# Values quantised beside the routing, its norms and pair sums and the query row copies on GpSimd

## The chip, the cores and the metric

One core of one Trainium2 chip runs the whole program. The metric is device time in microseconds, median of the runs. Engines: PE (TensorE), DVE (VectorE), ACT (ScalarE), POOL (GpSimd), SP (SyncE, which only issues DMAs here).

## The reference, cut to what matters

2048 tokens of 256 channels (16 tiles of 128 tokens) pass two layers. In short:

```python
x = x + wkv(layernorm(x), ctx)                       # stage a, a recurrence
q = layernorm(x) @ Wq                                # stage b, product keys: 4 heads, 2 halves
s1, i1 = top_k(sim1, 8); s2, i2 = top_k(sim2, 8)     # of 128 keys each
final, pk = top_k(s1[..., :, None] + s2[..., None, :], 8)   # 64 pair sums
x = x + sum(silu(x_norm . e_down[idx]) * relu(final) * e_up[idx])
q = fq_sym(layernorm(x) @ Wq + bq, per row and head) # stage c, attention, 16 heads of 16
k = fq_sym(ctx @ Wk + bk, per row and head)
v = fq_sym(ctx @ Wv + bv, per head channel, over ALL 2048 tokens)
x = x + fq_unsigned(softmax(q k^T)) v @ Wp + bp
x = x + experts(layernorm(x))                        # stage d
```

`fq_sym` finds the largest magnitude, scales to 127, rounds, and scales back. The values v depend on ctx alone, not on x.

## The kernel before, in words

The four stages are written one behind the other, each as one or more blocks. Within a block each engine runs its own list of instructions in order, and only semaphores tie them together; at a block's end all engines meet. What an engine does and in which order is written out by hand.

**Stage a** also computes the values (`vT`, channels x tokens) and SP writes them to the DRAM tensor `values`.

**Stage b, first block (routing).** After the norm statistics, DVE normalises tile i (`norm_tile`, L88, three tiles before the first score and then one per tile), PE turns it (L97), ACT copies it to `xnT` (L412), PE multiplies it by the mixed keys into `psS` (L498, two buffers). DVE then takes the 8 largest of each of the 8 groups (L431, L434), adds the pair sums (L437) and takes the 8 largest sums per head (L442, L445). After 16 tiles DVE works out the chosen experts' numbers (L449 to L482), while PE and ACT run the 16 `products` of the first 512 tokens (L341, L350). The second block (not changed) spreads and applies the experts and makes the keys.

**Stage c, first block (projection).** DVE normalises, PE turns and projects (`project`, L934), DVE adds the bias (L899), finds the scale of each head (L901 to L904) and rounds to `q_int` (L908). ACT copies `q_int` three times side by side to `qrows` (`query_rows`, L833), PE turns these rows (`rows_of`, L925), ACT moves them to `staged` (`store_rows`, L826) and SP to DRAM. ACT first scales `wq` and `bq` by 0.25. Between the tiles DVE also quantises the values, read back from DRAM: largest (L863), scale, round (L870), subtract (L873), scale `wp` (L878); PE turns them in the second half (L944) and DVE copies them to `values` (L912). At the block's end SP waits for all query rows and loads the second half of the first pair's queries (L779).

**Stage c, second block (attention).** POOL fills `vh` with zeros, loads the values of two pairs of heads and the negative scales `sq` (L1117); DVE takes the scores from PSUM with that scale (L1218), POOL makes the offset (L1122), ACT the exponentials (L1186). 256 (head, tile) steps follow.

## Time and profile before

| | us |
|---|---|
| median of 3 runs (1827.32 to 1827.95) | 1827.61 |
| the profiled execution's own time | 1828.31 |
| its span, first to last instruction | 1826.4 |
| busy: PE / DVE / ACT / POOL | 1491.3 / 1336.2 / 864.5 / 363.8 |
| mean granted TensorE clock, share of full | 0.940 |

The rows below give times in us from the start of the span. A timeline row reads: start, length, engine, line, instruction, out<-in, shape, count, and in brackets how long the engine was idle before it and what ended that. A busy share says little by itself; what counts is which engine the others wait for in each stretch.

### The profile page before, as it was taken

What the parts mean: (1) busy time and instruction counts of PE and PEld (TensorE: products, weight loads), DVE (VectorE), ACT (ScalarE), POOL (GpSimd) and SP (SyncE); (2) the same over time, 40 slices, a digit from 0 to 9 for tenths busy, and PEclk for the clock granted to TensorE, in tenths of its full rate; (3) what the DMA queues carried; (4) which work ended last, traced back from release to release, by engine and by line L of the source; (5) the groups of instructions that cost most, each with busy time, mean ns of one, the idle gap of its engine ahead of it and who ended that gap; (6) DMA issues with size and microseconds to landing.
All of it is one profiled execution on the core that took longest, in us unless ns stands there. A gap on an engine that the chain in (4) does not pass through costs nothing. (4 is left out here: it accounts for less than half of the span.)

```text
span 1826.4 us, 34445 instructions
## 1 busy us (share of the span) xinstructions
PE 1491.3 (82%) x11492; PEld 988.5 (54%) x11492; DVE 1336.2 (73%) x2990; ACT 864.5 (47%) x1383; POOL 363.8 (20%) x604
## 2 busy tenths in 40 slices
PE   3476988999755888888788888878999499999990
PEld 2232456767643455555455554546655377777770
DVE  7889778777856999999899999997552133333336
ACT  5300211121026899989889898982211122222220
POOL 0000013222311311111111111110047333333330
PEclk9689999999978899999999999999799799999995
DMA  3120199000024999999999999994022599999987
GB/s 115 50 89 1 26 310 91 13 18 18 19 84 104 164 178 186 174 191 179 182 161 188 178 185 187 172 163 94 1 88 98 167 299 300 295 296 300 297 253 238
DMA packets 563419, 280.93 MB, mean 154 GB/s; under 512 B 469153, under 2 KB 538674, under 8 KB 562130
## 3 DMA queue, kind: packets, MB, share of 16 engines
q1 hardware_dynamic: 535362, 248.20, 63.2%
q0 software_dynamic: 8976, 24.65, 3.5%
q10 hardware_dynamic: 18944, 6.29, 1.6%
q8 instruction: 81, 1.33, 0.3%
q14 instruction: 56, 0.46, 0.1%
HBM read 120.35 MB, written 58.06 MB: 98 GB/s over the span
## 5 line engine op out<-in xcount | busy, mean ns | idle before, releaser
L1218 DVE TENSOR_SCALAR_CACHE_REDUCE c_scores<-c_psS,c_sq 128x1024 f32<-128x1024 f32 x256 | 313.2, 1279 | 20.1 <-POOL c_sq L1117 11.0
L1218 DVE TENSOR_SCALAR_CACHE_REDUCE ctxT<-c_psS,c_sq 128x1024 f32<-128x1024 f32 x256 | 313.7, 1277 | 4.8 <-PE c_psS L1027 3.4
L1027 PE MATMUL c_psS<-c_kh,c_qh 48*128 48x512 bf16 x1024 | 201.4, 395 | 116.8 <-DVE c_scores L1218 61.6
L1186 ACT ACTIVATE c_counts<-c_scores,c_row 128x2048 int16<-128x2048 f32 x128 | 255.6, 1997 | 20.8 <-DMA c_countsD<-c_counts 15.6
L1186 ACT ACTIVATE c_counts<-ctxT,c_row 128x2048 int16<-128x2048 f32 x128 | 255.7, 1997 | 12.0 <-DMA c_countsD<-c_counts 8.8
L1054 PE MATMUL c_psO<-c_countsD,c_vh 128*32 128x128 f16 x3072 | 214.3, 220 | 0.0
L1758 DVE TENSOR_TENSOR d_b_hidden<-d_b_gate,d_psH 128x128 f32<-128x128 f32 x123 | 35.6, 289 | 236.8 <-ACT d_b_gate L1737 236.8
L1694 PE MATMUL d_psH<-d_colsT,d_wide 128*128 128x128 f32 x1476 | 184.9, 275 | 0.0
L1054 PEld LDWEIGHTS c_psO<-c_countsD,c_vh 128*32 128x32 f16 x3072 | 183.4, 97 | 0.0
L1122 POOL TENSOR_SCALAR c_row<-c_row 128x1 f32<-128x1 f32 x256 | 73.9, 289 | 548.8 <-DVE c_scores L1218 281.6
L1694 PEld LDWEIGHTS d_psH<-d_colsT,d_wide 128*128 128x128 f32 x1476 | 172.9, 188 | 0.7 <-issue 0.3
L1027 PEld LDWEIGHTS c_psS<-c_kh,c_qh 48*128 48x128 bf16 x1024 | 48.4, 93 | 219.2 <-DVE c_scores L1218 103.4
L1664 POOL DMA_INDIRECT sorted_y<-d_rows_out,d_rows_in x123 | 117.7, 957 | 236.3 <-DVE d_rows_out L1766 234.8
L717 PE MATMUL b_psO<-pk_up,buffer 128*128 128x256 f32 x512 | 117.1, 388 | 8.3 <-DVE resid L648 8.3
L1729 ACT ACTIVATE d_colsT<-d_psX 128x256 f32<-128x256 f32 x123 | 47.2, 384 | 149.8 <-PE d_psX L1684 149.8
L717 PEld LDWEIGHTS b_psO<-pk_up,buffer 128*128 128x128 f32 x512 | 99.0, 195 | 30.0 <-DVE buffer L643 12.8
L341 PE MATMUL b_psD<-xnT,pk_downT 128*128 128x512 f32 x256 | 113.4, 597 | 1.7 <-PEq L384 1.7
L1037 PE MATMUL c_psP<-ident,c_counts 128*128 128x128 f32 x512 | 113.5, 304 | 0.0
L1054 PE MATMUL c_psO<-c_countsT,c_vh 128*32 128x128 f16 x1024 | 103.3, 222 | 8.8 <-DMA c_countsD<-c_counts 8.8
L1194 ACT ACTIVATE c_countsT<-c_psP 128x256 int32<-128x256 int32 x256 | 97.1, 380 | 25.9 <-PE c_psP L1037 21.7
L350 ACT ACTIVATE pk_act<-b_psD 128x512 f32<-128x512 f32 x64 | 38.2, 597 | 136.9 <-PE b_psD L341 136.9
L1736 ACT ACTIVATE d_b_gate<-d_psH 128x128 f32<-128x128 f32 x123 | 34.2, 278 | 119.7 <-PE d_psH L1694 119.7
(249 smaller groups left out, 2294.0 us busy)
## 6 DMA issues: line engine op xcount, KB each, us to landing
d_wide<-in_wide_d SPq DMA_DIRECT2D x123, 496.0 KB, 4.0
d_rows_in<-sorted_x SPq DMA_DIRECT2D x123, 130.0 KB, 4.4
sorted_x<-zeros SPq DMA_DIRECT2D x1, 15744.0 KB, 61.8
ctxT<-sorted_y SPq DMA_DIRECT2D x16, 512.0 KB, 5.1
d_rest<-in_rest_d SPq DMA_DIRECT2D x123, 48.0 KB, 3.8
c_qh<-c_qT SPq DMA_DIRECT2D x14, 384.0 KB, 5.1
keys<-pk_packed ACTq DMA_DIRECT2D x16, 256.0 KB, 2.9
c_qT<-c_staged SPq DMA_DIRECT2D x16, 256.0 KB, 2.8
```

Of the source, the lines that this page charges most:

```text
L341: last = nc.tensor.matmul(psD[:, n % 2, :], downT[:, c, r * P:(r + 1) * P], xnT[:, c, blk * BLK:(blk + 1) * BLK], start=(c == 0), stop=(c ...
L717: last = nc.tensor.matmul(psO[:, 0:DIM], hid[:, r, :], up[:, r, :], start=(r == 0), stop=(r == PK_ROWS - 1))
L1027: nc.tensor.matmul(psS[:, half, r * BLK:(r + 1) * BLK], qh[rows, q, u, i * P:(i + 1) * P], kh[rows, q, u, half * BLK:(half + 1) * BLK], st ...
L1037: last = nc.tensor.transpose(psP[:, j % 2, c, :], pairs[:, c * P:(c + 1) * P], ident[:, :])
L1054: last = nc.tensor.matmul(psO[rows, bank, t0:t0 + P], vh[:, q, c // 2, c % 2, u, :], turned.bitcast(F16), start=(c == 0), stop=(c == TILES ...
L1122: nc.gpsimd.tensor_scalar(r[:, 2:3], r[:, 0:1], r[:, 1:2], LN255, ALU.min, ALU.add).then_inc(s["bias_ready"], 1)
L1186: nc.scalar.activation(counts[:, j % RING, :], score_row(j), ACT.Exp, bias=row[:, j % RING, 2:3], scale=-1.0, accum_out=sums[:, q, place:p ...
L1194: nc.scalar.activation(countsT[:, j % RING, :, :, :].rearrange("p c k z -> p (c k z)").bitcast(I32), psP[:, j % 2, 0:PAIRED, :].rearrange( ...
L1218: nc.vector.tensor_scalar(score_row(j)[:, half * HALFW:(half + 1) * HALFW], psS[:, half, :], sq[:, q, 1, i, u:u + 1], None, ALU.mult, ALU. ...
L1664: nc.gpsimd.indirect_dma_start(out=expert_rows, out_offset=bass.IndirectOffsetOnAxis(ap=rows_in[:, x, TAG:TAG + 1].bitcast(U32), axis=0), ...
L1694: last = nc.tensor.matmul(psH[0:width, x % 2, k * P:(k + 1) * P], w_up(x, c, k * P, width), colsT[:, x % 2, c, :], start=(c == 0), stop=(c ...
L1729: nc.scalar.activation(colsT[:, x % 2, :, :], psX[:, x % 2, 0:DIM].rearrange("p (c t) -> p c t", c=CH), ACT.Copy).then_inc(s["x_back"], 1)
```

## The change

**Routing.** `norm_tile` and the pair sums are POOL instructions now. POOL normalises four tiles before the first pair sum, and stays three tiles ahead. DVE takes the largest pairs one tile later (`largest_pairs(i - 1)` behind `largest_keys(i)`), and `sums` has two buffers. The values are loaded at the block's start; DVE finds their scales once, behind tile 2; POOL rounds them in eight parts of 512 columns beside tiles 3 to 10; PE turns two tiles of values behind each score from tile 8 on (into `psD`), ACT copies them to `v_turned`, and SP writes that to a new DRAM tensor. PE waits for the last copy before the `products`.

**Projection.** All work on values is gone from it; SP loads the turned values. `wq` and `bq` aren't scaled by 0.25 any more; instead the scale's floor is 4e-8 and `sq` gets the factor -0.25 in one instruction. PE waits for `wq` only at the first `project`. The copies to `qrows` run on POOL, which also zeroes `vh` here. The last query loads (`q_late`) move from the end of this block to the start of attention's list on SP.

**Attention.** POOL makes `sq` before `vh`, and scales `wp` there; nothing else changes.

```diff
@@ stage_product_keys @@
+            def norm(i):
+                if i >= 4:
+                    pool.wait_ge(s["transposed"], tiles_done + i - 3)
+                nc.gpsimd.tensor_scalar(xn[:, i % 4, :], resid[:, i, :], mv[:, i, 0:1], work[:, 2, i:i + 1],
+                                        ALU.subtract, ALU.mult).then_inc(s["normed"], 1)
+            def pair_sums(i):
+                pool.wait_ge(s["scores_used"], i + 1)
+                pair = top_v[:, i % 2, :, :].rearrange("p (h z) k -> p h z k", z=2)
+                nc.gpsimd.tensor_tensor(sums[:, i % 2, :, :, :],
+                                        pair[:, :, 0, :].unsqueeze(3).to_broadcast([P, PK_HEADS, PK_TOP, PK_TOP]),
...
+            def round_values(k, c):
+                part = slice(k * BLK, (k + 1) * BLK)
+                pool.wait_ge(s["v_scaled"], 1)
+                link(nc.gpsimd.tensor_scalar(v_raw[:, c, part], v_raw[:, c, part], v_scale[:, c, 2:3], ROUND, ALU.mult, ALU.add))
+                nc.gpsimd.tensor_scalar(v_int[:, c, part], v_raw[:, c, part], ROUND, None, ALU.subtract).then_inc(s["v_ready"], 1)
+            pool.wait_ge(s["rstd_ready"], 1)
+            for i in range(NORMED_AHEAD):
+                norm(i)
+            for i in range(TILES):
+                if i + NORMED_AHEAD < TILES:
+                    norm(i + NORMED_AHEAD)
+                if V_SCALED_AT <= i < V_SCALED_AT + CH * BLKS:
+                    round_values((i - V_SCALED_AT) // CH, (i - V_SCALED_AT) % CH)
+                pair_sums(i)
...
+            for i in range(TILES):
+                largest_keys(i)
+                if i:
+                    largest_pairs(i - 1)
+                if i == V_SCALED_AT - 1:
+                    value_scales()
+            link(largest_pairs(TILES - 1))
...
+                if j >= V_TURNED_AT:
+                    for v in range(2 * (j - V_TURNED_AT), 2 * (j - V_TURNED_AT + 1)):
+                        turn_values(v)
             pe.wait_ge(s["wide_in"], 32)
+            pe.wait_ge(s["v_back"], TILES)
...
@@ stage_attention, first block @@
-            for slot in range(STAGED):
-                sp.wait_ge(s[f"rows_out{slot}"], TILES // STAGED * 16)
-            for r in range(2):
-                load_queries(sp, 0, r, slice(TOKENS // 2, TOKENS), "q_late")
...
+            link(nc.gpsimd.memset(vh[:, :, :, :, :, :], 0.0))
+            for i in range(TILES):
+                pool.wait_ge(s["quantised"], i + 1)
+                if i >= 2:
+                    pool.wait_ge(s["rows_tr"], i - 1)
+                nc.gpsimd.tensor_copy(qrows[:, i % 2, :, 0:K3].rearrange("p h (j d) -> p h j d", j=3),
+                                      q_int[:, i % 2, :, :].unsqueeze(2).to_broadcast([P, HEADS, 3, HD])).then_inc(s["q_rows"], 1)
...
-            nc.scalar.activation(wq[:, :, :], wq[:, :, :], ACT.Copy, scale=0.25).then_inc(s["w_scaled"], 1)
-                if i:
-                    query_rows(i - 1, act)
-            pe.wait_ge(s["w_in"], 32)
-            pe.wait_ge(s["w_scaled"], 1)
+                if i == 0:
+                    pe.wait_ge(s["w_in"], 32)
@@ stage_attention, second block @@
+                nc.gpsimd.tensor_scalar(sq[:, q, :, :], q_scale[:, :, pair * 2:pair * 2 + 2], -0.25, None, ALU.mult).then_inc(s["scale_ready"], 1)
-            nc.gpsimd.memset(vh[:, :, :, :, :, :], 0.0).then_inc(s["pool_chain"], 1)
```

How the lists move. DVE in the routing, from the statistics' last step; before (xn is the normalised tile, pk_top_v/pk_top_i the keys' largest, pk_sums the pair sums, pk_best their largest):

```order
L76 TENSOR_TENSOR work<-work 128x16
L88 TENSOR_SCALAR xn<-resid,mv,work 128x256 x3
L431 MAX pk_top_v<-b_psS 128x8 x8
L434 MAX_INDEX pk_top_i<-pk_top_v,b_psS 128x8 x8
L437 TENSOR_TENSOR pk_sums<-pk_top_v 128x256
L442 MAX pk_best<-pk_sums 128x8 x4
L445 MAX_INDEX pk_best_i<-pk_best,pk_sums 128x8 x4
L88 TENSOR_SCALAR xn<-resid,mv,work 128x256
L431 MAX pk_top_v<-b_psS 128x8 x8
L434 MAX_INDEX pk_top_i<-pk_top_v,b_psS 128x8 x8
L437 TENSOR_TENSOR pk_sums<-pk_top_v 128x256
L442 MAX pk_best<-pk_sums 128x8 x4
```

and now, from the first tile's key indices on:

```order
L488 MAX_INDEX pk_top_i<-pk_top_v,b_psS 128x8 x8
L485 MAX pk_top_v<-b_psS 128x8 x8
L488 MAX_INDEX pk_top_i<-pk_top_v,b_psS 128x8 x8
L495 MAX pk_best<-pk_sums 128x8 x4
L498 MAX_INDEX pk_best_i<-pk_best,pk_sums 128x8 x4
L485 MAX pk_top_v<-b_psS 128x8 x8
L488 MAX_INDEX pk_top_i<-pk_top_v,b_psS 128x8 x8
L495 MAX pk_best<-pk_sums 128x8 x4
L498 MAX_INDEX pk_best_i<-pk_best,pk_sums 128x8 x4
L504 TENSOR_REDUCE v_scale<-pk_v_raw 128x1 x2
L506 TENSOR_SCALAR v_scale<-v_scale 128x2
L507 RECIPROCAL v_scale<-v_scale 128x2
```

The norm and the pair sums are gone from DVE's list, the pairs' largest stand one tile later, and instructions on the values' scales stand behind tile 2 (two reductions, a scale and a reciprocal). POOL's list in the same place, which was empty before, from the first norm:

```order
L427 TENSOR_SCALAR xn<-resid,mv,work 128x256 x4
L434 TENSOR_TENSOR pk_sums<-pk_top_v 128x256
L427 TENSOR_SCALAR xn<-resid,mv,work 128x256
L434 TENSOR_TENSOR pk_sums<-pk_top_v 128x256
L427 TENSOR_SCALAR xn<-resid,mv,work 128x256
L434 TENSOR_TENSOR pk_sums<-pk_top_v 128x256
L427 TENSOR_SCALAR xn<-resid,mv,work 128x256
L441 TENSOR_SCALAR pk_v_raw<-pk_v_raw,v_scale 128x512
L442 TENSOR_SCALAR pk_v_int<-pk_v_raw 128x512
L434 TENSOR_TENSOR pk_sums<-pk_top_v 128x256
L427 TENSOR_SCALAR xn<-resid,mv,work 128x256
```

Eight such groups with the two roundings stand beside tiles 3 to 10. In the projection, the steady part of ACT's list before (c_psT holds turned norms, c_qrows the tripled rows, c_psR the turned rows):

```order
L844 ACTIVATE xnT<-c_psT 128x2x128
L833 ACTIVATE c_qrows<-c_q_int 128x16x48
L826 ACTIVATE c_staged<-c_psR 128x1024
L844 ACTIVATE xnT<-c_psT 128x2x128
L833 ACTIVATE c_qrows<-c_q_int 128x16x48
L826 ACTIVATE c_staged<-c_psR 128x1024
L844 ACTIVATE xnT<-c_psT 128x2x128
```

and now:

```order
L920 ACTIVATE xnT<-c_psT 128x2x128 x4
L913 ACTIVATE c_staged<-c_psR 128x1024
L920 ACTIVATE xnT<-c_psT 128x2x128
L913 ACTIVATE c_staged<-c_psR 128x1024
L920 ACTIVATE xnT<-c_psT 128x2x128
L913 ACTIVATE c_staged<-c_psR 128x1024
L920 ACTIVATE xnT<-c_psT 128x2x128
```

The copies to c_qrows, each waiting for DVE's rounding, no longer stand between ACT's two kinds of moves. They stand in POOL's list, which now reads through the block's end into attention:

```order
L900 MEMSET c_vh 128x2048
L906 CAST c_qrows<-c_q_int 128x16x48 x16
L875 UNCONDITIONAL_BRANCH
L1123 UNCONDITIONAL_BRANCH
L1129 TENSOR_SCALAR c_sq<-c_q_scale 128x32
L1132 COPY c_vh<-c_values 128x32x16
L1129 TENSOR_SCALAR c_sq<-c_q_scale 128x32
L1132 COPY c_vh<-c_values 128x32x16
L1148 TENSOR_SCALAR c_wp<-c_wp,v_scale 128x256 x2
L1141 TENSOR_SCALAR c_row<-c_row 128x1
```

The copies are the only work left to POOL in the projection once vh is zeroed, and c_sq is its first instruction in attention (it was the fourth).

## Rows read from the trace of the kernel before

**Rows 1.** Windows: busy us (x instructions) by engine, PEclk, DMA share, GB/s.

```profile
92.00:198.00 106.00, 79.89 (x181) 33.93 (x182) 97.02 (x610) 9.82 (x21) 0.00 (x0) 0.90 0.10 37
...
518.00:577.40 59.40, 36.97 (x248) 27.11 (x248) 48.20 (x144) 31.97 (x49) 2.04 (x2) 0.83 0.41 115
```

**Rows 2.** Timeline of DVE, one tile of the routing, and its last instruction.

```profile
105.83 0.41 DVE L88 TENSOR_SCALAR xn<-resid,mv,work 128x256 f32<-128x256 f32 x1
106.15 1.68 DVE L431 MAX8 pk_top_v<-b_psS 128x8 f32<-128x128 f32 x8
...
110.01 0.41 DVE L437 TENSOR_TENSOR pk_sums<-pk_top_v 128x256 f32<-128x256 f32 x1
...
110.45 0.61 DVE L442 MAX8 pk_best<-pk_sums 128x8 f32<-128x64 f32 x4
...
112.00 0.41 DVE L88 TENSOR_SCALAR xn<-resid,mv,work 128x256 f32<-128x256 f32 x1
...
217.87 0.43 DVE L482 TENSOR_SCALAR pk_packed<-pk_best 128x512 f32<-128x512 f32 x1
```

**Rows 3.** Timeline of PE in the routing, and ACT's last product there.

```profile
93.83 6.10 PE L498 MATMUL b_psS<-buffer,xnT 128*128 128x512 f32 x8
...
106.57 3.60 PE L498 MATMUL b_psS<-buffer,xnT 128*128 128x512 f32 x8
...
149.83 5.29 PE L498 MATMUL b_psS<-buffer,xnT 128*128 128x512 f32 x8
...
189.29 27.63 PE L341 MATMUL b_psD<-xnT,pk_downT 128*128 128x512 f32 x64
...
216.96 0.60 ACT L350 ACTIVATE pk_act<-b_psD 128x512 f32<-128x512 f32 x1 [1.12 <-PE b_psD L341]
```

**Rows 4.** Groups of instructions in the projection, DVE: busy us, mean ns.

```profile
L863 DVE TENSOR_REDUCE c_v_scale<-c_vT 128x1 f32<-128x2048 f32 x2 | 4.6, 2282 | 6.6 <-DMA c_vT<-values 6.6
```

**Rows 5.** Timeline of DVE, projection and the start of attention.

```profile
529.21 2.29 DVE L863 TENSOR_REDUCE c_v_scale<-c_vT 128x1 f32<-128x2048 f32 x1 [6.60 <-DMA c_vT<-values]
...
546.32 0.42 DVE L899 TENSOR_TENSOR c_q_row<-c_psQ,c_bq 128x256 f32<-128x256 f32 x1
...
548.39 1.22 DVE L873 TENSOR_SCALAR c_v_int<-c_vT 128x2048 bf16<-128x2048 f32 x1
...
549.52 0.42 DVE L899 TENSOR_TENSOR c_q_row<-c_psQ,c_bq 128x256 f32<-128x256 f32 x1
...
588.37 1.28 DVE L1218 TENSOR_SCALAR_CACHE_REDUCE c_scores<-c_psS,c_sq 128x1024 f32<-128x1024 f32 x1 [11.03 <-POOL c_sq L1117]
```

**Rows 6.** Timeline of PE, ACT, SP and POOL in the projection and behind it.

```profile
524.25 1.09 PE L97 MATMUL c_psT<-ident,xn 128*128 128x128 f32 x4 [10.59 <-ACT c_wq L840]
...
525.39 2.07 PE L934 MATMUL c_psQ<-c_wq,xnT 128*128 128x256 f32 x4
...
538.13 0.69 PE L97 MATMUL c_psT<-ident,xn 128*128 128x128 f32 x2 [0.64 <-DVE xn L88]
...
541.93 0.66 PE L97 MATMUL c_psT<-ident,xn 128*128 128x128 f32 x2
...
577.72 2.83 ACT L826 ACTIVATE c_staged<-c_psR 128x1024 bf16<-128x1024 bf16 x3
...
584.09 0.78 SPq L779 DMA_DIRECT2D c_qh<-c_qT  x2
...
585.28 1.80 POOL L1124 MEMSET c_vh<- 128x2048 f16 x1 [65.16 <-POOLq L793]
```

**Rows 7.** By line: duration ns min/median/max, first and last start, forms.

```profile
L571 POOL CAST pk_rows<-pk_rows x48: 397/800/1276, 255.7 to 508.9; 128x256 bf16<-128x256 f32 x48
...
L577 POOL TENSOR_TENSOR pk_rows<-pk_rows x32: 669/992/998, 256.5 to 508.2; 128x256 f32<-128x256 f32 x32
```

**Rows 8.** Groups of instructions: busy us, mean ns, idle before them.

```profile
L833 ACT ACTIVATE c_qrows<-c_q_int 128x768 bf16<-128x768 int16 x16 | 13.5, 842 | 22.9 <-DVE c_q_int L908 22.1 <-PE c_psR L925 0.8
...
L1110 POOL COPY c_vh<-c_values 128x512 f16<-128x512 f16 x2 | 1.2, 611 | 0.1
```

More of the change, by code:

```diff
@@ L75, in norm_statistics @@
     link(nc.vector.tensor_scalar(work[:, 3, :], work[:, 3, :], -0.5, 1.5, ALU.mult, ALU.add))
-    link(nc.vector.tensor_tensor(work[:, 2, :], work[:, 2, :], work[:, 3, :], ALU.mult))
+    last = nc.vector.tensor_tensor(work[:, 2, :], work[:, 2, :], work[:, 3, :], ALU.mult)
+    if ready is None:
+        link(last)
+    else:
+        last.then_inc(ready, 1)
 def norm_std(nc, act, work, var_ready, std_ready, layer):
@@ L360, in stage_product_keys @@
     top_i = first("pk_top_i", [P, TILES, G8, PK_TOP], U32)
-    sums = first("pk_sums", [P, PK_HEADS, PK_TOP, PK_TOP])
+    sums = first("pk_sums", [P, 2, PK_HEADS, PK_TOP, PK_TOP])
     best = first("pk_best", [P, TILES, PK_HEADS, PK_TOP])
@@ L414, in _ @@
                                      ACT.Copy).then_inc(s["evacuated"], 1)
+                if i >= V_TURNED_AT + 2:
+                    for v in range(2 * (i - V_TURNED_AT - 2), 2 * (i - V_TURNED_AT - 1)):
+                        keep_values(v)
+            for v in range(TILES - 4, TILES):
+                keep_values(v)
             for n in range(PK_ROWS):
@@ L486, in _, with turn_values @@
         def _(pe):
+            def turn_values(v):
+                pe.wait_ge(s["v_ready"], CH * (v * P // BLK + 1))
+                if v == 0:
+                    pe.wait_ge(s["tables"], 1)
+                if v >= 2:
+                    pe.wait_ge(s["v_back"], v - 1)
+                for c in range(CH):
+                    last = nc.tensor.transpose(psD[:, v % 2, 0:P].bitcast(BF16)[:, c * P:(c + 1) * P],
+                                               v_pairs[:, c, v // 2, :, v % 2] if v < 2 * PAIRED else v_int[:, c, v * P:(v + 1) * P],
+                                               v_identb[:, :])
+                last.then_inc(s["v_tr"], 1)
             for i in range(TILES + 1):
```

184 lines of the change are left out of this document (77 added, 107 removed).

## The prediction

> **What bounds the kernel now.** I read the windows by stage first, then the waits of the busiest engine in each, then the timelines at the places where the lists change. The reader should see two things in the windows [rows 1]. In the routing DVE is busy 97.0 of 106 us while PE is busy 79.9 and GpSimd not at all; the timeline shows no gap in it: a tile takes 112.00 - 105.83 = 6.17 us of nothing but DVE work [rows 2]. So what leaves DVE's list there shortens the stage, if PE and GpSimd can follow. In the projection DVE is busy only 48.2 of 59.4 us, and its gaps have names: 6.6 us for the values' load, then at the end 11.0 us until GpSimd has made `c_sq` in attention [rows 5]. PE starts its first transpose only once ACT has scaled `wq`, 10.6 us idle [rows 6]. Behind this, attention's steps and the experts are not touched, and nothing runs beside them that has its own deadline; each us won before attention's first step should reach the end.
>
> **Routing, what goes.** 13 norms stand behind the first score (tiles 3 to 15). One costs DVE 106.15 - 105.83 = 0.32 us from start to start: 4.2 us. 16 pair sums at 110.45 - 110.01 = 0.44 us: 7.0 us [rows 2]. Together 11.2 us.
>
> **Routing, what comes.** Two reductions of 2048 columns, at 2282 ns each as the same ones take in the projection now [rows 4]: 4.6 us, and two instructions on two columns. No row above shows those; a norm of 256 columns steps by 0.32 [rows 2], so both cost between 0 and 0.64, I take 0.4. The start is later: GpSimd's norm 0 and 1 stand before PE's second transpose. Its dearer neighbour, the two-input operation of 256 columns, takes 0.669 us undisturbed [rows 7]; against DVE's 0.32 that is 0.35 each, at most 0.7 in all and at least 0; I take 0.5, as nothing suggests that one input is slower than two. DVE's balance: 11.2 - 4.6 - 0.4 - 0.5 = 5.7 us earlier.
>
> **Can the others follow?** A DVE tile is 6.17 - 0.32 - 0.44 = 5.4 us now. PE needs 3.6 us of scores at the full clock, 5.29 in the tiles where the clock dipped, 6.10 in the first tile at the low level [rows 3], plus a transpose and, from tile 8, some 0.4 for the values' four transposes. Its score j is released when DVE has read keys j - 2 and is needed some 6.9 us later (one DVE tile and the 1.5 us of pairs), so also a dipped tile passes. The whole block ends when DVE and ACT are both through: DVE at 217.87 + 0.43 = 218.30 [rows 2], ACT at 216.96 + 0.60 = 217.56 [rows 3]. This cover is thin: 0.74 us. From DVE's keys of tile 13 on, which release PE's last score in both kernels, DVE's list gains one pairs step (1.55) and loses three sums (1.3), PE's gets the last transposes and the wait for two copies by ACT, some 1.2 us. PE's last score was a 5.29-like one before, so the margin is between -0.2 and +1.5 us. I put 0.5 of loss on it: **5.2 us** from the routing, bounds 4 and 6.5.
>
> **GpSimd's load there.** Per tile 3 to 10: one norm, two roundings of 512 columns, one pair sum. Nearest rows: the 512-column copy at 611 ns [rows 8], the two-input operation of 256 columns at 0.669 undisturbed and 0.998 at worst [rows 7]. From below 0.4 (the undisturbed cast of 256 columns) + 2 x 0.61 + 0.67 = 2.3 us, from above (all at 0.998 per 256 columns) 1 + 4 + 1 = 6.0 us. Between, near 3.5; the cover is 5.4 us a tile, and `largest_pairs` asks for the sum only after a whole set of keys. At 6.0 it would add 8 x 0.6 = 5 us.
>
> What makes GpSimd slow in these rows is DVE: the cast takes 397 ns when DVE stands still and 800 in the median, beside bf16 operations with two tile inputs [rows 7]. The Trainium skill (SBUF — State Buffer, Who interferes with whom) says that a DVE operation with two SBUF inputs or in a two-port mode shares a port pair with GpSimd, and one with at most one SBUF input outside those modes doesn't. By it MAX8, FIND_INDEX8 and the reductions leave GpSimd alone, and the lower sum would hold; no run shows it yet. The Trainium skill (GPSIMD Engine Reference, Engine selection) speaks against the change: elementwise work belongs on VectorE, two-input operations being about twice as slow on GpSimd. The trace agrees on the ratio only in part (0.669 against DVE's 0.44 step), and the price is paid off the path.
>
> **Projection.** Times here are those of the trace before, shifted as the routing moves. PE's transposes of tiles 0 and 1 no longer wait for `wq`; the first `project` starts when `wq` and `bq` have landed, some 0.7 us before 524.25, when ACT's scaling let PE go [rows 6]. With 2.07 us at the low clock it is done at 525.6, and DVE starts there, not behind the values' load and its first reduction, at 531.5 (529.21 + 2.29) [rows 5]. A tile costs DVE 549.52 - 546.32 = 3.20 us from start to start, of which 549.52 - 548.39 = 1.13 is value work: 2.07 remain [rows 5]. PE at the full clock needs less than that, since ACT's evacuation no longer stands behind DVE's rounding of the tile before. At the low clock PE sets the pace: 541.93 - 538.13 = 3.80 us a tile [rows 6]. Now PE works densely from about 523.5 on; in the routing the first tile's scores from 93.83 on ran at the low level and those at 106.57 at the full one [rows 3], in the projection the clock was back only behind 542 [rows 6], after a start with long idle times. I take low-clock steps for three tiles (2.7, 3.7 and 3.5, the first without row transposes), then 12 of 2.1: tile 15 starts at 525.6 + 9.9 + 25.2 = 560.7 and its rounding ends 1.7 later, at 562.4. Before, it ended at 588.37 - 11.03 - 0.4 (two last copies of values) = 576.9 [rows 5]. Gain **14.5 us**; if the clock rises at 530 it is 16, if as late as before (542) 12.
>
> The cover of the copies on GpSimd: 2.1 us a tile. ACT took 842 ns for 768 columns; GpSimd's 512 columns in 611 ns [rows 8] and 256 in 397 ns [rows 7] differ by 214 ns per 256 columns, so 768 take 0.83 us; from above three times the median 0.80, 2.4 us. I take 0.85, since most DVE work here is one-input f32; then DVE's wait (two tiles back) never shows.
>
> **The boundary.** Before: rounding of tile 15 done at 576.9; ACT's moves end 577.72 + 2.83 = 580.55; SP then waits for the stores to land and issues the last loads until 584.87; attention begins at 585.28; GpSimd zeroes `vh` (1.80), loads it and makes `sq`, and DVE starts at 588.37 [rows 5, 6]. Behind the rounding's end that is 8.4 us to the block and 3.1 to DVE. Now: copy (0.95 with its wait), turn (0.6), move (1.0), SP's issue (0.6), block change 0.45: 3.6 us. Then `sq` takes some 0.3 and PE's first scores 1.0, so DVE starts at +1.0. Gain 4.8 + 2.1 = **6.9 us**. GpSimd must still load `vh` twice and scale `wp` before the first offset, near 3.0 us, which the first two score halves (1.0 + 2.4) cover by 0.4. The moved loads are needed at step 8, 19 us in; SP then owes nothing else before the first exponentials. The early queries are issued behind the twelfth store, four tiles of 2.1 us before the last, so PE asks for them some 7 us after their issue; what they take beyond that, attention would wait (rival 5).
>
> **Sum.** 5.2 + 14.5 + 6.9 = 26.6 us off the profiled execution's 1828.3 (1.9 of it lie outside the span): 1801.7. The runs' median is 0.7 lower: **1801 us**. Differences under 0.2% (3.7 us) can hardly be told from no change.
>
> **Rivals.**
> 1. *GpSimd's copies set the projection's pace* (14 in 100). For it: a copy beside DVE work took 800 ns per 256 columns in the median, 1276 at worst [rows 7]; the source is int16, which no row has; DVE's rounding reads two tiles. At 2.5 to 2.9 us a tile the projection is 6 to 11 us longer: 1807 to 1812. At 3.8 (worst row) nothing of the projection's gain is left and the kernel is near 1826.
> 2. *GpSimd late in the routing* (7 in 100): 6.0 to 6.5 us a tile for eight tiles, 5 to 9 us: 1806 to 1810. Against it: only the worst row gives 6.0.
> 3. *PE stays at its low clock through the projection* (5 in 100): 3.8 us a tile [rows 6], end near 525.6 + 15 x 3.8 + 1.7 = 584, 7 us later than before; with the rest, 5 us faster, 1823. Against it: the window's mean is 0.83 [rows 1] and PE's work per us becomes denser.
> 4. *Slower*: one mechanism, the roundings on GpSimd. They decide once a tile with roundings takes 5.4 + 26.6/8 = 8.7 us, so 3.3 us per rounding of 512 columns; then 1828, and 8 us more for each further us. No row comes near (2.0 at worst). 3 in 100.
> 5. *The early queries aren't hidden* (5 in 100): 2 to 4 us, 1804.
>
> The forecast has 66 in 100, with its own range 1797 to 1806 from the bounds above. The range 1797 to 1811 takes in the rivals 2 and 5 and most of 1. Faster 0.95, same 0.02, slower 0.03.
>
> **What would show it.** In the changed trace: DVE's step between tiles in the routing 5.4 us and no wait for `pk_sums`; routing's last DVE instruction near 212.5; the first `c_q_row` some 6 us earlier against the stage's start, then steps of 2.1; no DVE wait for GpSimd; attention's first score 4.6 us behind the last rounding instead of 11.4. The prediction is wrong if GpSimd's copies last over 2 us, if PE's clock doesn't come back before tile 5, or if ACT's last product ends the routing by more than 1 us.

## The result and the profile after

The changed kernel takes 1795.96 us (median of 4 runs, 1793.78 to 1798.55) beside 1827.78 before (4 runs, 1827.32 to 1829.95), a ratio of 0.983 with a 95% interval of 0.981 to 0.984: 31.8 us less. Forecast were 26.6 us and 1801.0, range 1797 to 1811. The direction is right, the forecast gain is 5 us too small and the median lies 1 us below the range. The profiled execution took 1797.82 us, span 1796.1, mean granted clock 0.944.

Windows after, the routing from 2.7 us behind its first statistic to its last largest pairs (as in the window before), and the projection to its last rounding (busy us and instructions of PE, PEld, DVE, ACT, POOL, then PEclk, DMA share, GB/s):

```profile
91.00:188.00 97.00, 76.33 (x212) 34.57 (x213) 87.92 (x581) 14.43 (x37) 46.63 (x48) 0.94 0.19 73
508.70:550.10 41.40, 30.24 (x216) 23.14 (x216) 35.82 (x118) 20.88 (x33) 17.63 (x19) 0.88 0.56 142
```

DVE is still what the routing waits for: 87.9 busy us of 97, and 7.9 of the rest are the wait for the first score. In the projection DVE is now busy 35.8 of 41.4 us, where it had 48.2 of 59.4 [rows 1]. DVE in the routing, the end of tile 2, the values' scales, tiles 3 and 4, and the block's last instruction:

```profile
113.45 4.46 DVE L504 TENSOR_REDUCE v_scale<-pk_v_raw 128x1 f32<-128x2048 f32 x2
...
118.23 1.66 DVE L485 MAX8 pk_top_v<-b_psS 128x8 f32<-128x128 f32 x8
...
122.07 0.59 DVE L495 MAX8 pk_best<-pk_sums 128x8 f32<-128x64 f32 x4
...
123.49 1.67 DVE L485 MAX8 pk_top_v<-b_psS 128x8 f32<-128x128 f32 x8
...
208.10 0.43 DVE L551 TENSOR_SCALAR pk_packed<-pk_best 128x512 f32<-128x512 f32 x1
```

A tile takes 123.49 - 118.23 = 5.26 us (before 6.18), the scales 118.23 - 113.45 = 4.78 once. There is no idle time in front of `pk_sums`. GpSimd in the routing, by groups (busy us, mean ns, idle before):

```profile
L427 POOL TENSOR_SCALAR xn<-resid,mv,work 128x256 f32<-128x256 f32 x16 | 19.5, 1224 | 0.8 <-DVE work L77 0.8
L442 POOL TENSOR_SCALAR pk_v_int<-pk_v_raw 128x512 bf16<-128x512 f32 x8 | 11.9, 1492 | 0.7
L434 POOL TENSOR_TENSOR pk_sums<-pk_top_v 128x256 f32<-128x256 f32 x16 | 10.0, 625 | 42.9 <-DVE pk_top_i L488 42.9
L441 POOL TENSOR_SCALAR pk_v_raw<-pk_v_raw,v_scale 128x512 f32<-128x512 f32 x8 | 5.5, 687 | 4.4 <-DVE v_scale L507 4.4
```

A tile with roundings costs it 1.22 + 0.69 + 1.49 + 0.63 = 4.03 us (estimated 3.5), and it waits for DVE in front of every sum. The projection's start, DVE then POOL:

```profile
509.96 2.58 DVE L70 TENSOR_SCALAR work<-mv 128x16 f32<-128x16 f32 x1
...
517.75 0.42 DVE L944 TENSOR_TENSOR c_q_row<-c_psQ,c_bq 128x256 f32<-128x256 f32 x1 [2.75 <-PE c_psQ L971]
...
519.88 0.42 DVE L944 TENSOR_TENSOR c_q_row<-c_psQ,c_bq 128x256 f32<-128x256 f32 x1
...
521.96 0.42 DVE L944 TENSOR_TENSOR c_q_row<-c_psQ,c_bq 128x256 f32<-128x256 f32 x1
```

```profile
508.96 1.80 POOL L898 MEMSET c_qrows<- 128x2048 bf16 x1
510.70 1.80 POOL L900 MEMSET c_vh<- 128x2048 f16 x1
...
519.75 0.84 POOL L906 CAST c_qrows<-c_q_int 128x768 bf16<-128x768 int16 x1 [7.24 <-DVE c_q_int L950]
521.78 0.94 POOL L906 CAST c_qrows<-c_q_int 128x768 bf16<-128x768 int16 x1 [1.20 <-PE c_psR L959]
```

Two things are to be seen: the steps are 2.1 us from the first tile on, and a DVE instruction on 16 columns takes 2.58 us; it ends at 512.54, with GpSimd's second memset (512.50). The boundary, DVE then POOL:

```profile
549.59 0.42 DVE L950 TENSOR_TENSOR c_q_int<-c_q_row,c_amax 128x256 int16<-128x256 f32 x1
554.59 1.28 DVE L1242 TENSOR_SCALAR_CACHE_REDUCE c_scores<-c_psS,c_sq 128x1024 f32<-128x1024 f32 x1 [4.58 <-PE c_psS L1048]
```

```profile
553.88 0.31 POOL L1129 TENSOR_SCALAR c_sq<-c_q_scale 128x32 f32<-128x32 f32 x1 [2.98 <-POOLq L875]
```

DVE's first score stands 4.58 us behind the last rounding; before, it was 11.4, and `c_sq` the last to come [rows 5].

Each kernel was profiled three times (runs further down). By stretches, in us, first profile, second, third, and the difference of the means:

| stretch | before | after | difference | forecast |
|---|---|---|---|---|
| routing: first statistic to first keys | 10.7, 10.2, 10.4 | 10.8, 11.4, 11.1 | +0.7 | +0.5 |
| first keys to last pairs | 97.9, 97.9, 97.9 | 89.1, 89.1, 89.1 | -8.8 | -6.2 |
| projection: first statistic to first query row | 13.4, 12.4, 12.8 | 9.0, 9.0, 9.0 | -3.9 | -5.9 |
| first query row to last rounding | 45.4, 45.4, 45.4 | 32.3, 32.3, 32.3 | -13.1 | -8.6 |
| last rounding to attention's first score | 11.4, 11.4, 11.4 | 4.6, 4.6, 5.1 | -6.7 | -6.9 |
| attention: first score to last row of counts | 651.7, 654.0, 653.8 | 655.4, 652.2, 654.0 | +0.7 | 0 |

The first five sum to -31.8. That this is also the difference of the medians is chance: the profiled executions differ by 29.9 us in their means (1828.4 and 1798.5). Of the 1.9 between, 0.7 is attention's. Another 1.0 lies between the last pairs and the projection's first statistic, a stretch that the table leaves out (320.3, 319.4, 320.4 us before, 320.7, 321.4, 320.9 after). No run tests whether the change has a part in it. (The forecast's further 0.5 us, for the products behind the last pairs, would stand there too.)

### The profile page after: what moved, and what is told of

It is laid out like the page before. It is cut to its first block and busy times, and to the rows that moved or that the text cites. A ratio compares the mean times of both kernels' runs of the same rounds, so it can differ in the third digit from the quotient of the medians.

```text
span 1796.1 us, 34433 instructions
## 1 busy us (share of the span) xinstructions
PE 1485.5 (83%) x11492; PEld 987.4 (55%) x11492; DVE 1314.9 (73%) x2936; ACT 856.1 (48%) x1381; POOL 423.8 (24%) x663
## 5 line engine op out<-in xcount | busy, mean ns | idle before, releaser
L802 PEld LDWEIGHTS b_psO<-pk_up,buffer 128*128 128x128 f32 x512 | 99.0, 195 | 30.0 <-DVE buffer L728 12.8
L1075 PE MATMUL c_psO<-c_countsT,c_vh 128*32 128x128 f16 x1024 | 103.9, 223 | 11.2 <-DMA c_countsD<-c_counts 10.7
```

Source lines behind the costliest of these rows:

```text
L802: last = nc.tensor.matmul(psO[:, 0:DIM], hid[:, r, :], up[:, r, :], start=(r == 0), stop=(r == PK_ROWS - 1))
L1075: last = nc.tensor.matmul(psO[rows, bank, t0:t0 + P], vh[:, q, c // 2, c % 2, u, :], turned.bitcast(F16), start=(c == 0), stop=(c == TILES ...
```

## Experiments

The experiments ran in four groups, each with its own runs of the kernel before (medians 1829.3, 1829.2, 1829.9 and 1829.5 us). Single runs of one kernel spread over 3 to 9 us, once over 1.4. So the stretches of the profile decide, and a median confirms only what is large beside this spread.

**Is attention longer by the change?** `a1_again` and `a6_control` are the changed kernel unedited, `c1_before` and `c2_before` the kernel before unedited.

> The changed kernel once more, nothing edited. Its first profile gained 33.8 us up to attention's first score and lost 3.8 of them in attention (656.5 us from the first score to the last store of counts, against 652.7 before), where nothing was changed. Theory: attention's length scatters from execution to execution with the DMAs beside it, the change has no part in it; then the own times of this kernel spread over some 4 us (1793.5 to 1799), the first score stands at 554.6 again, and attention lasts anything between 652.5 and 657, the difference of two executions' own times being the difference of their attentions. Rival: the change makes attention longer (its loads issued later, another address for its buffers); then each profile of it shows 656 to 657, and times near 1794 have another cause.

> The changed kernel unedited, on the same chip as the next two, as their measure. Theory (attention's length scatters by itself): up to attention's first score the same as in its other two profiles, 34 us less than before give or take 2.5 for the scatter of the stages without a change; from the first score to the last store of counts any length from 650 to 656; median 1796 to 1798. The rival (attention is longer by the change) wants 655 to 656.

> The kernel before, unedited, profiled again. Theory (attention's length scatters in both kernels): it differs from the 651.7 us (first score to last row of counts) of its first profile by up to 4 us, and the kernel's own time with it. Rival (the change has made attention longer): 651.7 within 1 us again, while the changed kernel and its relatives have a mean of 653.5.

> The kernel before, unedited, a third profile, with the same expectations as the second.

Measured: `a1_again` 1798.06 us (1797.21 to 1800.34), `a6_control` 1797.21 (1794.93 to 1798.77), `c1_before` 1828.10, `c2_before` 1828.78. Attention took 652.2 and 654.0 us in the changed kernel, 654.0 and 653.8 in the one before. Both scatter, by 3.2 and 2.4 us, and the means differ by 0.7. What differs is how long DVE stands idle in attention. Here are its waits for PE's scores in the kernel before, first and second profile (engine, line, awaited: us, times, longest):

```profile
DVE c_scores L1218 <- PE c_psS L1027: 8.8, 7, 4.9
...
DVE ctxT L1218 <- PE c_psS L1027: 3.4, 6, 0.7
```

```profile
DVE c_scores L1218 <- PE c_psS L1027: 9.6, 7, 5.4
...
DVE ctxT L1218 <- PE c_psS L1027: 4.8, 7, 1.0
```

These waits make 2.2 of the 2.3 us between the two. In the third profile it is 0.4 us of them and 1.7 us more of waits for ACT's counts. Why PE or ACT come later in one execution than in another, no run shows. The 3.8 us that attention lost in the first pair of profiles were a short attention beside a long one. A cost of the change of about a microsecond can't be excluded. The profile of `a1_again` also shows that its expectation was too strong in putting the whole difference of two executions down to attention: its first score came 2.4 us later than in the changed kernel's first profile, 0.95 of it ahead of the routing, 0.65 ahead of the routing's first keys and 0.7 between the last pairs and the projection.

**GpSimd's memsets.** In `a2_vh_late` only the place of one memset changes:

```diff
-            link(nc.gpsimd.memset(vh[:, :, :, :, :, :], 0.0))
...
             for i in range(TILES):
                 pool.wait_ge(s["quantised"], i + 1)
+                if 3 <= i < 5:
+                    link(nc.gpsimd.memset(vh[:, i - 3, :, :, :, :], 0.0))
```

> GpSimd's zeroing of vh (1.80 us) is taken from behind the zeroing of qrows and put, in two halves of 0.9 us, ahead of the copies of tiles 3 and 4. Theory: a write-only memset on GpSimd holds up DVE's TENSOR_SCALAR of 128x16, which took 2.58 us in the changed kernel, 0.84 before beside one memset, and ends with the memsets; with one memset gone it takes 0.84 again, the first row of queries comes 7.3 us behind the stage's first statistic instead of 9.0, and the halves fit in GpSimd's 1.1 us of idle time per tile: 1.2 to 1.8 us faster than the changed kernel. Rival: the instruction is slow because its source was just written or for another reason of its own; then it stays at 2.58 and nothing is won, or the halves delay PE's row transposes and the gain comes back in tiles 3 and 4.

Measured: 1796.65 us (1795.39 to 1798.26), 1.4 below `a1_again`, but the stretches don't bear that out (below). DVE at the stage's start and beside tile 3, and POOL there:

```profile
510.23 0.84 DVE L70 TENSOR_SCALAR work<-mv 128x16 f32<-128x16 f32 x1
...
522.70 0.41 DVE L93 TENSOR_SCALAR xn<-resid,mv,work 128x256 f32<-128x256 f32 x1
...
524.77 1.24 DVE L93 TENSOR_SCALAR xn<-resid,mv,work 128x256 f32<-128x256 f32 x1
```

```profile
524.91 0.95 POOL L904 MEMSET c_vh<- 128x1024 f16 x1 [1.12 <-PE c_psR L960]
```

The instruction on 16 columns is back at 0.84, and the first row stands at 7.7 instead of 9.0 (0.6 of it is now PE's wait for `bq`). But the norm of 256 columns takes 1.24 us instead of 0.41 beside each half: first row to last rounding is 33.9 us instead of 32.3. Together the two stretches are 0.4 us longer than in the changed kernel, so the 1.4 us of the medians are scatter and not a gain. The theory holds in its mechanism, that a GpSimd memset holds up DVE's TENSOR_SCALAR, and its own cure ran into it: GpSimd had the time, DVE hadn't. It was the norm that was held, though its row starts 0.14 us ahead of the memset's (524.77 and 524.91). (The Trainium skill, SBUF — State Buffer, Who interferes with whom: a TENSOR_SCALAR in a two-port mode and GpSimd exclude each other for a whole instruction. By that rule the trace agrees, and my forecast used it only for the reverse direction.)

`b1_memsets` puts the memset where DVE waits, and shortens the other:

```diff
-            nc.gpsimd.memset(qrows[:, :, :, :], 0.0).then_inc(s["consts"], 1)
+            nc.gpsimd.memset(qrows[:, :, :, K3:PADDED], 0.0).then_inc(s["consts"], 1)
...
+            pool.wait_ge(s["normed"], tiles_done + 3)
             link(nc.gpsimd.memset(vh[:, :, :, :, :, :], 0.0))
...
-            sp.dma_start(bq[:, :], g["bq_d"].to_broadcast([P, DIM])).then_inc(s["w_in"], 16)
+            sp.dma_start(bq[:, :], g["bq_d"].to_broadcast([P, DIM])).then_inc(s["bq_in"], 16)
...
-                    dve.wait_ge(s["w_in"], 32)
+                    dve.wait_ge(s["bq_in"], 16)
...
-                    pe.wait_ge(s["w_in"], 32)
+                    pe.wait_ge(s["w_in"], 16)
```

> Three edits at the projection's start: GpSimd zeroes only the 16 of 64 columns of qrows that the copies don't write, and zeroes vh once DVE's first three norms are done, in the stretch in which DVE waits for the first projection; PE's first projection waits for wq alone and DVE for bq. Theory: a GpSimd memset holds DVE's TENSOR_SCALAR; with none beside them, that of 128x16 takes 0.3 us, not 2.58, and the first query row comes 1.8 to 2.3 us earlier against the stage's first statistic (7.0 against 9.0), with nothing given back later: 1.8 to 2.3 us faster than the control. Rival: the zeroing of vh holds the first small TENSOR_SCALAR of tile 0 or another wait (the weights' load) takes over at 7.7; then 1.3 or less.

```profile
510.21 0.17 DVE L70 TENSOR_SCALAR work<-mv 128x16 f32<-128x16 f32 x1
...
515.59 0.42 DVE L945 TENSOR_TENSOR c_q_row<-c_psQ,c_bq 128x256 f32<-128x256 f32 x1 [2.75 <-PE c_psQ L972]
```

The instruction takes 0.17, the first row stands 6.59 us behind the first statistic (509.00) instead of 8.99, and first row to last rounding is 32.2 as in the changed kernel: 2.4 us won in the stretch, and the rival falls. These are the three edits together; how much each of them gives was not run. The median, 1796.94 (1793.53 to 1799.37) beside 1797.21, doesn't show it; attention took 655.6 us in its profile. In the time of the whole kernel this gain is not shown by this run.

**Copies on GpSimd.** `a3_copies_act` moves them back into ACT's list:

```diff
+                if i:
+                    query_rows(i - 1, act)
                 if i >= 3:
                     store_rows(i - 3, act)
```

> The copies of the query rows stand on ACT again, between its two moves, everything else as in the changed kernel. Theory: ACT then has 0.4 + 0.84 + 1.0 us a tile and its evacuation of the next tile stands behind DVE's rounding, so the step is 2.3 to 2.6 us instead of 2.07, and PE, less dense, gets its clock back some tiles later than 5.5 us after its first transpose: projection 4 to 9 us longer, 1800 to 1805. Rival: the values' work was all that held the projection, and ACT has idle time enough (it waits for DVE 22 us before); then the steps stay at 2.1 and the time within 1 us.

Measured: 1807.08 us (1802.01 to 1809.44), 9.0 above `a1_again`, a little beyond the 4 to 7 us of the expected time. First row to last rounding is 39.3 us instead of 32.3, and the boundary 5.6 instead of 4.6, as ACT's last moves pile up. DVE's query rows of tiles 3, 4 and 5:

```profile
524.51 0.42 DVE L948 TENSOR_TENSOR c_q_row<-c_psQ,c_bq 128x256 f32<-128x256 f32 x1
...
527.56 0.42 DVE L948 TENSOR_TENSOR c_q_row<-c_psQ,c_bq 128x256 f32<-128x256 f32 x1 [0.89 <-PE c_psQ L975]
...
529.69 0.42 DVE L948 TENSOR_TENSOR c_q_row<-c_psQ,c_bq 128x256 f32<-128x256 f32 x1
```

The steps alternate, 3.05 and 2.13 us, mean 2.6. PE's full clock was back at the same place (a tile's two transposes in 0.44 us, 5.55 us behind the first transposes), so that part of the expectation was wrong: ACT's list costs these 7 us, not the clock. The run also splits the 13.1 us of this stretch: 45.4 us become 39.3 with the values' work gone and the copies still on ACT, and 32.3 with the copies on GpSimd. In the kernel before, DVE stood idle for only 1.5 of the 45.4 us, so by an estimate from that, moving the copies alone could have won hardly more than 1.5: the second move pays only behind the first.

**The boundary.** `a4_loads_end`:

```diff
+            for slot in range(STAGED):
+                sp.wait_ge(s[f"rows_out{slot}"], TILES // STAGED * 16)
+            for r in range(2):
+                load_queries(sp, 0, r, slice(TOKENS // 2, TOKENS), "q_late")
```

(at the end of the projection's SP list again, and gone from the head of attention's).

> The last query loads stand at the end of the projection block again, with their waits for all stores of rows. Theory: attention's block starts 4.1 to 4.8 us later behind the last rounding (near 8.2 instead of 3.8), its first score too, and attention itself is no shorter than in the changed kernel's own scatter: 4 to 5 us slower, near 1800. Rival: the loads beside attention's first steps are what cost attention 3.8 us; then attention lasts 652.7 in this kernel, and the time is the changed kernel's within 1 us.

Measured: 1802.16 us (1794.66 to 1803.58), 4.1 above `a1_again`. The boundary is 7.56 us instead of 4.6, 2.9 more and not 4.1 to 4.8. Attention took 650.6 us in the profile, which is less than the rival wants; but `p1_pause`, which leaves the loads where the change put them, has 650.4, so this length doesn't decide. The median speaks against the rival, which had the time within 1 us: three of the four runs lie 4 to 5.5 us above the median of `a1_again`, the profiled one 3.4 below it.

Attention's first PE instruction stood 8.3 us behind the last rounding before, 3.9 in the changed kernel's first profile, 6.8 here and 4.8 in `a3_copies_act`. So of the first pair's 6.8 us, 4.5 are the block's earlier start (forecast 4.8) and 2.4 what follows it (forecast 2.1). Of the 4.5, put back one at a time, the loads are worth 2.9 and ACT's last moves 1.0. No run took `c_sq` back behind `vh`; that the 2.4 come from it and the earlier memset is read from the list.

**The routing, piece by piece.** `r1_norms_dve` gives DVE its norms back (two tiles ahead), `r2_sums_dve` its sums, `r5_no_lag` besides puts each tile's pairs directly behind its sums, `r6_link` is the changed kernel with one wait more:

```diff
r1_norms_dve:
+                    norm_tile(nc, dve, i + 2, resid, xn, mv, work, s["normed"], s["transposed"], tiles_done)
                 largest_keys(i)
r2_sums_dve:
                 largest_keys(i)
+                pair_sums(i)
r5_no_lag, on top of it:
-                if i:
-                    largest_pairs(i - 1)
+                last = largest_pairs(i)
r6_link:
-                    largest_pairs(i - 1)
+                    link(largest_pairs(i - 1))
```

> The routing's norms are DVE's again, two tiles ahead; the pair sums and the values' roundings stay on GpSimd. Theory: the norm costs DVE its 0.32 us step for each of the 13 tiles normalised behind the first score, and GpSimd's margin is of no importance: DVE's step goes from 5.26 to 5.58 us, the stretch from the first keys to the last pairs from 89.1 to about 93.2 us, 4 us slower. Rival: moved norms gain less, since the first score comes earlier with DVE's norms (GpSimd's take 1.22 us each, the second is late for PE by 0.7 us): then the first keys stand 0.7 us earlier against the stage's start and the loss is 3.4.

> The pair sums are DVE's again, each behind its own tile's keys; the pairs' largest stay one tile behind, norms and roundings stay on GpSimd. Theory: 16 sums at 0.44 us come back, 7.0 us; the rest of what the routing won over the forecast (8.8 against 5.2, of it 2.1 by pairs that step 1.41 instead of 1.55) is the lag of the pairs, which stays: first keys to last pairs 96.1 us. Rival: the 2.1 come from the sums' being elsewhere, as DVE then waits on its own chain between sum and pairs; then 98.2.

> Pair sums on DVE, and each tile's largest pairs stand directly behind its sums, as before; norms and roundings stay on GpSimd. Theory: the lag of one tile is what the forecast costed at nothing: DVE no longer waits on its own results between indices and sums and between sums and pairs, 0.27 us a tile. Then DVE's step is 5.86 us here, against 5.59 with sums on DVE and the lag, and first keys to last pairs take 98.8 us instead of 94.8: 1810.5. Rival: the rest of the routing's gain has another cause (PE's dips, first tile); then the step stays near 5.6 and the stretch below 96.

> The changed kernel with one edit: DVE waits again for its own last FIND_INDEX8 of the pairs before it goes on, as the kernel before did at each tile's end. Theory: this wait is what is missing between the forecast's 5.2 us and the routing's 8.9; it costs 0.13 us a tile, DVE's step is 5.39 instead of 5.26, and first keys to last pairs 91.1 instead of 89.1, 2 us slower. Rival: the index reads overlap whatever follows, the wait costs nothing; then 89.1, and the 2 us come from elsewhere.

| | median (range), us | DVE's step | first keys to last pairs |
|---|---|---|---|
| changed kernel, `a6_control` | 1797.21 (1794.93 to 1798.77) | 5.26 | 89.1 |
| `r1_norms_dve` | 1805.07 (1801.45 to 1807.63) | 5.58 | 94.8 |
| `r2_sums_dve` | 1806.54 (1803.63 to 1807.83) | 5.59 | 94.8 |
| `r5_no_lag` | 1807.28 (1806.43 to 1809.26) | 5.72 | 96.9 |
| `r6_link` | 1799.21 (1798.91 to 1801.97) | 5.39 | 91.1 |

A norm costs DVE 0.32 us, as forecast; the stretch lost 1.5 us more than its 4.2, 1.3 of them one wait for PE's slow score behind the pause for the scales. Its rival, an earlier first score, is half right. PE's first score started 1.67 us behind the last statistic there, beside 3.10 in the changed kernel, but it took 6.20 us beside 4.75 to 5.39, and the first keys came 10.8 us behind the first statistic, within the changed kernel's 10.8 to 11.4. A sum costs 0.33, not 0.44: the other 0.11 to 0.13 was DVE's wait for its own sum, which `r5_no_lag` brings back (5.72 against 5.59) even with sums on DVE. `r6_link` brings back the other own wait, 0.13 us a tile and 2.0 in all, as expected. Both expectations of `r5_no_lag` were too coarse: I had given the lag 0.27 us, and it is 0.13. Here is DVE of `r6_link`, to be set beside the rows 122.07 and 123.49 above:

```profile
123.69 0.59 DVE L495 MAX8 pk_best<-pk_sums 128x8 f32<-128x64 f32 x4
...
125.22 1.68 DVE L485 MAX8 pk_top_v<-b_psS 128x8 f32<-128x128 f32 x8
```

1.53 us of pairs with the wait, 1.42 without. The 8.8 us are then: norms 13 x 0.32 = 4.2, sums 16 x 0.33 = 5.3, waits of DVE on itself 16 x (0.11 + 0.13) = 3.8, less 4.8 for the scales: 8.5. The last 0.3 us are not accounted for.

`r3_no_scales` leaves out the values' scales (they are set to 1), `r4_parts1024` rounds in parts of 1024 columns:

```diff
r3_no_scales:
-                if i == V_SCALED_AT - 1:
-                    value_scales()
r4_parts1024:
-                part = slice(k * BLK, (k + 1) * BLK)
+                part = slice(k * 2 * BLK, (k + 1) * 2 * BLK)
```

> Left out: the values' scales (both reductions, the scale, the reciprocal); GpSimd sets the scale to 1 at the stage's start, so values are not scaled, and everything else is done as before. Theory: the scales cost DVE 4.78 us once and nothing else; first keys to last pairs 84.3 us, 4.8 us faster. Rival 1: the pause of 4.8 us gave GpSimd time that it needs; without it sums come late and less is won. Rival 2: PE's slow scores behind the pause (6.16 us for tile 4 against 3.6) cost something too, and over 5.3 are won.

> GpSimd rounds the values in four parts of 1024 columns instead of eight of 512, beside tiles 3 to 6. Its work in such a tile is then 1.22 + 0.62 + 2 x 2.19 = 6.2 us against DVE's 5.26. Theory: a sum is asked for only one set of keys later (3.84 us), so the four tiles' excess, 3.8 us in all, is nearly covered; DVE waits for sums 0 to 1 us in all, and the time is the same within 1 us. Rival: the margin counts tile by tile, 3.8 us slower.

Measured: `r3_no_scales` 1792.00 us (1791.50 to 1792.91) and 84.2 us from first keys to last pairs: the scales cost their 4.8 us and nothing else. `r4_parts1024` 1797.64 (1793.80 to 1801.88) and 89.0. GpSimd's tile there, and it doesn't wait for DVE any more:

```profile
123.07 1.11 POOL L441 TENSOR_SCALAR pk_v_raw<-pk_v_raw,v_scale 128x1024 f32<-128x1024 f32 x1
124.27 2.77 POOL L442 TENSOR_SCALAR pk_v_int<-pk_v_raw 128x1024 bf16<-128x1024 f32 x1
127.01 0.62 POOL L434 TENSOR_TENSOR pk_sums<-pk_top_v 128x256 f32<-128x256 f32 x1
127.61 1.22 POOL L427 TENSOR_SCALAR xn<-resid,mv,work 128x256 f32<-128x256 f32 x1
```

5.75 us a tile, half a microsecond over DVE's step for four tiles, and DVE never waits: the lag of the pairs covers it. So the parts of 512 columns were not needed for the time.

**The clock in the projection.** `p1_pause` adds a pause:

```diff
+                if i == 0:
+                    for c in range(4):
+                        link(nc.vector.tensor_reduce(amax[:, 0, 0, 0:1], resid[:, 0:8, :].rearrange("p i d -> p (i d)"), AX.X, ALU.max, apply_absolute_value=True))
                 dve.wait_ge(s["projected"], i + 1)
```

> Added, with no use for the result: four reductions of 2048 columns on DVE ahead of the first query row in the projection, 9.2 us, of which 2.75 us were idle. The pause is about that of the kernel before (two reductions and the load). Theory: PE's idle stretch in it puts the return of the clock off by some tiles, so the forecast's three low-clock tiles come from the pause and not from the projection's start: the steps behind it are 3.5 to 4.4 us for two or three tiles instead of 2.1, and the kernel loses 6.4 us by the pause and 3 to 5 by the clock, 1807.5 to 1809.5. Rival: the clock comes back 5.5 us behind the first transposes whatever PE does; the steps are 2.1 and 6.4 us are lost, 1804.5.

Measured: 1804.93 us (1802.55 to 1807.90), 6.9 above `a1_again`: 6.4 by the pause and 0.7 by the steps. PE around it, two transposes of a tile by their length:

```profile
528.98 0.69 PE L102 MATMUL c_psT<-ident,xn 128*128 128x128 f32 x2 [6.56 <-DVE xn L93]
529.46 1.92 PE L974 MATMUL c_psQ<-c_wq,xnT 128*128 128x256 f32 x4
531.17 1.06 PE L962 MATMUL c_psR<-c_identb,c_qrows 128*128 128x128 bf16 x8
532.02 0.64 PE L102 MATMUL c_psT<-ident,xn 128*128 128x128 f32 x2
532.45 1.25 PE L974 MATMUL c_psQ<-c_wq,xnT 128*128 128x256 f32 x4
```

The clock came back near 532.5, 15.5 us behind the first transposes (516.98), not 5.5: with the idle stretch it came back later. But that cost 0.7 us, since PE stands a tile ahead of DVE: only two of DVE's steps grow, to 2.57 and 2.32 from 2.07. The theory missed the size. The rival's 1804.5 came near, but its reason is wrong, since it had the clock back after 5.5 us whatever PE does.

**A better version.** `b2_scales_early` is `b1_memsets` with the scales in DVE's wait for the first score:

```diff
+            for c in range(CH):
+                sp.dma_start(v_raw[:, c, :], g["values_d"].rearrange("(c p) t -> p c t", p=P)[:, c, :]).then_inc(g["v_in"] if c else s["v_half"], 16)
...
+            value_scales()
             for i in range(TILES):
                 largest_keys(i)
```

> As the kernel with the three edits at the projection, and the values' scales are found ahead of the first tile's keys, where DVE waited 7.9 us for the first score; the values are loaded in two halves, and each reduction waits for its own. Theory: the scales' 4.8 us go under that wait but for what the second half's landing (8.2 us from issue for the whole) leaves over, 0 to 1 us: first keys to last pairs 84.2 us as without scales, first keys at most 1 us later, 5.5 to 7 us faster than the control. Rival: the reductions beside GpSimd's first norms slow these, or the load lands late; the first keys come over 2 us later and half of it is lost.

```profile
93.91 2.29 DVE L505 TENSOR_REDUCE v_scale<-pk_v_raw 128x1 f32<-128x2048 f32 x1 [2.23 <-DMA pk_v_raw<-values]
96.41 2.29 DVE L505 TENSOR_REDUCE v_scale<-pk_v_raw 128x1 f32<-128x2048 f32 x1 [0.21 <-DMA pk_v_raw<-values]
...
100.04 1.68 DVE L486 MAX8 pk_top_v<-b_psS 128x8 f32<-128x128 f32 x8 [0.93 <-PE b_psS L579]
```

Measured: 1790.14 us (1788.54 to 1793.69), ratio to before 0.979 (0.977 to 0.980), beside 0.982 (0.981 to 0.983) for `a6_control` on the same chip: 7.1 us faster than the changed kernel, and no run of one reaches into the other's. First keys to last pairs take 84.3 us, and DVE still waits 0.93 us for the first score behind the scales, so they cost nothing.

## Why the prediction was wrong

Two terms of the sum were too small, the routing's by 2.9 us and the projection's by 2.5. The mechanisms that were forecast are there; each of the two terms rests on a row of the kernel before that was read as something else.

**Routing, 5.2 us forecast, 8.1 measured (8.8 less the later start).** The change was costed by rows that held more than the instructions: from start to start, 1.55 us of pairs held a wait of DVE for its own last index (0.13), and I carried that row over into the changed list without asking whether the wait was still there. It is not: the diff drops the `link`. That is 16 x 0.13 = 2.0 us, shown by `r6_link`. Further 0.5 us for the products was not lost: ACT's last product ended at 207.85, 0.7 us ahead of DVE. The terms for norms, sums (their own wait was in the 0.44) and scales (4.78 against 5.0) hold.

The later start came out near its 0.5 by luck. From DVE's last statistic to PE's first score it is 3.10 us in all three profiles of the changed kernel and 1.67 in all three before: 1.4 us, where the forecast had at most 0.7, since nothing suggested that an operation with one tile input is slower than one with two. It is: GpSimd's norm takes 1.22 us, its pair sum 0.62. PE's first score then gave half of it back:

```profile
94.29 4.75 PE L579 MATMUL b_psS<-buffer,xnT 128*128 128x512 f32 x8
```

It took 4.75, 5.39 and 5.08 us, where it had 6.10 [rows 3], 5.60 and 5.79. The mean granted clock over it was 0.76 in the first profile and 0.60 before. Why the full clock came sooner in it, no run shows.

**Projection, 14.5 forecast, 17.0 measured.** The failing step is "I take low-clock steps for three tiles (2.7, 3.7 and 3.5)". These three took 2.13, 2.08 and 2.07: PE had its full clock back for tile 3's transposes, where I had read the return "behind 542" from a trace in which PE idles 4.5 us in between. In `p1_pause` the return comes 10 us later, with 6.6 us of idle time in between.

The price of such a tile was misread too. The prediction says "At the low clock PE sets the pace: 541.93 - 538.13 = 3.80 us a tile". DVE's list of the kernel before shows that this is DVE's own step, 539.72 - 535.92 = 3.80, with work on values and without a gap in it:

```profile
535.92 0.42 DVE L899 TENSOR_TENSOR c_q_row<-c_psQ,c_bq 128x256 f32<-128x256 f32 x1
...
538.39 1.29 DVE L870 TENSOR_SCALAR c_vT<-c_vT,c_v_scale 128x2048 f32<-128x2048 f32 x1
539.72 0.42 DVE L899 TENSOR_TENSOR c_q_row<-c_psQ,c_bq 128x256 f32<-128x256 f32 x1
```

PE was the one that waited: at 538.13 it had been idle 0.64 us for DVE's norm [rows 6]. PE's own tile at the low clock is 532.02 - 528.98 = 3.04 us in `p1_pause`, and DVE's steps there are at most 2.57.

In the first pair of profiles the projection gained 17.6 us, 3.1 over the forecast. The three tiles are 3.6 of it. Another 1.0 is in the other twelve steps: 0.7 in the last two, which have no norm left and take 1.75 each, 0.3 in ten of 2.07 instead of 2.1. Against it stand 1.5 us by which the first row came later than forecast. This is a cost that I didn't see: `vh`'s memset went from a place where only `c_sq` waited to one beside DVE's statistics. Its price, 1.7 us (2.58 against 0.84), is shown by `a2_vh_late`. The prediction asked of the memset only what it costs GpSimd.

**Boundary, 6.9 forecast, 6.7 measured.** Right in the sum and near in its parts: 4.5 against 4.8 up to the block's start, 2.4 against 2.1 behind it. The 2.9 us of the moved loads are a part of the 4.5.

**The rivals.** Rival 1 is out: GpSimd's copies take 0.94 us (0.83 in the last three tiles) of 2.07 and it idles 1.1. Rivals 2 and 4 are out with 4.03 us a tile against 5.26, and `r4_parts1024` shows that 5.75 is carried too. Rival 3 is out by the steps. Rival 5 is out: PE had its first score ready 1 us behind attention's start.

**The range.** The bounds of the routing (6.5) and the projection (16) were too tight by 1.6 and 1.0 us. Worked out from them, the low end would be 1798.2; the prediction set 1797. That the median fell 1 us below this is within the scatter: three medians of this same kernel are 1795.96, 1798.06 and 1797.21, and two of them lie inside the range. That both terms were too small is not scatter, since the stretches show it in each profile.

## What to carry to other kernels

A duration read from start to start contains the waits in the list; before such a row is moved into a changed list, look in the diff for whether its `link` or semaphore is still there. A step between two rows of one engine need not be that engine's own: before it is taken as a price, look for who waits for whom inside it. An instruction that is moved to a free engine is not free for its neighbour: look for what the neighbour runs at that moment, and put a GpSimd memset where DVE waits for something else. And where an engine is idle ahead of a stage's first result, look there first for work that the steady loop carries.

## What the runs showed of the hardware

- A GpSimd MEMSET (write only) holds DVE's TENSOR_SCALAR from SBUF to SBUF to its end: 128x16 took 0.84 and 2.58 us beside memsets of 1.80 and 3.54 us, and 0.17 when a memset of 0.53 us was over before it, and 128x256 took 1.24 instead of 0.41 beside memsets of 0.95. BATCH_NORM_AGGREGATE beside the same memset took its 1.17 us in every profile.
- On GpSimd, TENSOR_SCALAR costs depend on more than size: 256 columns with two per-partition operands 1.22 us, 512 columns f32 to f32 0.69, the same to bf16 1.49.
- A wait of DVE for its own preceding result costs 0.11 to 0.13 us here, in lists where everything else follows without a gap: `r6_link` puts one such wait into each tile and its step goes from 5.26 to 5.39 us.
- Stages without a change scatter between executions of one kernel. Attention took 652.2 to 655.4 us in three profiles of the changed kernel, and whole runs of it 1793.78 to 1800.34 us. One profile of each side is not enough for a term of 4 us.
